# Row projection: row tiles turned ahead of keys, a fifth row tile split early, query transposes spread over three steps

### What does this kernel compute?

```python
def gat_layer(x, W, adj):
    proj = x @ W
    Wh, Ws = jnp.split(proj, 2, axis=-1)
    scores = Wh @ Ws.T
    a = jax.nn.softmax(scores, axis=-1) * adj
    return jax.nn.leaky_relu(a @ Wh + x, 0.01)

y = x
for l in range(2):
    y = gat_layer(y, W_stack[l], adj)
x = layernorm(x + y)
xw = maximum(sign(x), 0) @ sign(weight).T
x = layernorm(x + relu(adj @ xw))
```

### What was edited?

`FILL` is 5 where `RING` was 4: five row tiles are split before `evict_ready`, the fifth in layer 0 by ScalarE after its last square and by VectorE inside `scale_layer`, and in layer 1 in the fifth window after the attention's last. In layer 0, ScalarE takes the squares of rows 2 and 3 over from VectorE and makes them before W is split, and the scales of those tiles are made before W's low halves. The split of tile 2 is moved between W's two sides. On the SyncE queue both row tiles of a pair are transposed ahead of the keys of three pairs before. `make_rows` waits for the one eviction that frees its bank, not for those of the whole pair. In the attention the three query transposes of the next pair are issued in steps 2, 3 and 4, not all in step 2, and near the end the loads of `adj16` are moved by a window.

```diff
--- before.py
+++ after.py
@@ -219,7 +219,7 @@
 STEPS = 7
 WIDE = 6
 LAG = 3
-RING, X_RING = 4, 3
+RING, X_RING, FILL = 4, 3, 5
 LAST_ROWS = ((0, 1, 2, 3, 4), (4, 6, 7, 9, 10), (10, 12, 13, 15, 16))
 ADJ_RING, HALF_RING = 3, 3
 CAST_ROWS = 32
@@ -400,6 +400,8 @@
 
     def scale_layer(dve):
         dve.reduce_max(facts[:, 5:6], norms2[:], AX_X).then_inc(norm_peak, 1)
+        if layer == 0:
+            x_lo_half(dve, 4)
         dve.wait_ge(norm_all, layer + 1)
         chain.link(top_over_root(dve, facts[:, 11:12], facts[:, 6:7], facts[:, 20:21]))
         chain.link(dve.tensor_tensor(facts[:, 7:8], facts[:, 11:12], facts[:, 3:4], ALU.mult))
@@ -623,16 +625,14 @@
                 load_x(sp, i)
             turn_x(sp, 3)
         for i in range(J):
+            if 2 * i >= RING:
+                turn_x(sp, 2 * i)
+                turn_x(sp, 2 * i + 1)
+            if layer > 0 and i + 4 < J:
+                load_x(sp, i + 4)
             if i >= 3:
                 turn_keys(sp, i - 3)
-            if layer > 0 and i + 4 < J:
-                load_x(sp, i + 4)
-            if 2 * i >= RING:
-                turn_x(sp, 2 * i)
-            if i >= 3:
                 store_sums(sp, i - 3)
-            if 2 * i >= RING:
-                turn_x(sp, 2 * i + 1)
             if i >= J - 3:
                 turn_first_queries(sp, i - J + 3)
         turn_keys(sp, J - 3)
@@ -679,7 +679,7 @@
                            scale=scales[:, W_SCALE:W_SCALE + 1]).then_inc(w_hi, 1)
 
         def square_rows(t):
-            n = t if t < 2 else 2 + (t - FIRST) // 2
+            n = t if t < FIRST else FIRST + (t - FIRST) // 2
             act.wait_ge(load_sem(t // 2), landed_load(t // 2))
             if n >= 8:
                 act.wait_ge(squared, n - 7)
@@ -691,21 +691,25 @@
             square_rows(1)
             x_hi_half(act, 0)
             x_hi_half(act, 1)
+            square_rows(2)
+            square_rows(3)
             act.wait_ge(w_scale_ready, layer + 1)
             for side in (0, 1):
                 for c in range(DC):
                     halve_w(c, cols_of(side))
-            x_hi_half(act, 2)
+                if side == 0:
+                    x_hi_half(act, 2)
             square_rows(FIRST)
             x_hi_half(act, 3)
             for t in range(FIRST + 2, T, 2):
                 square_rows(t)
+            x_hi_half(act, 4)
         act.wait_ge(evict_ready, layer + 1)
         for i in range(last_pair):
             for two in (0, 1):
                 copy_rows(act, 2 * i + two, 0)
-                if 2 * i + RING + two < T:
-                    x_hi_half(act, 2 * i + RING + two)
+                if 2 * i + FILL + two < T:
+                    x_hi_half(act, 2 * i + FILL + two)
                 if i >= 1:
                     (keys_hi_half, sums_hi_half)[two](act, i - 1)
                 copy_rows(act, 2 * i + two, 1)
@@ -742,24 +746,23 @@
             peak_of_pieces(dve)
             x_lo_half(dve, 1)
             scale_w(dve)
+            dve.wait_ge(squared, FIRST)
+            scale_rows(dve, slice(2, FIRST))
             for side in (0, 1):
                 for c in range(DC):
                     lo_w(c, side)
-            square_rows(2)
-            square_rows(3)
-            scale_rows(dve, slice(2, FIRST))
             x_lo_half(dve, 2)
             square_rows(FIRST + 1)
             x_lo_half(dve, 3)
             for t in range(FIRST + 3, T, 2):
                 square_rows(t)
-            dve.wait_ge(squared, 2 + (T - FIRST) // 2)
+            dve.wait_ge(squared, FIRST + (T - FIRST) // 2)
         scale_rows(dve, slice(early, T))
         scale_layer(dve)
         for i in range(last_pair):
             for two in (0, 1):
-                if 2 * i + RING + two < T:
-                    x_lo_half(dve, 2 * i + RING + two)
+                if 2 * i + FILL + two < T:
+                    x_lo_half(dve, 2 * i + FILL + two)
                 if i >= 1:
                     (keys_lo_half, sums_lo_half)[two](dve, i - 1)
             begin_query_sums(dve, i)
@@ -769,7 +772,7 @@
         def make_rows(t, side):
             i, two = t // 2, t % 2
             if i >= 2:
-                pe.wait_ge(rows_copied, 4 * (first_pair + i - 1))
+                pe.wait_ge(rows_copied, 4 * (first_pair + i - 2) + 2 * two + side + 1)
             elif layer > 0 and (two, side) == (1, 1):
                 pe.wait_ge(accumulated, earlier_units - 1 + i)
             out = row_bank(t, side)
@@ -1067,9 +1070,11 @@
                 sp.wait_ge(signs_made, max(q, 1) + 1)
                 sp.dma_start_transpose(signs_t[:, :, q * P:(q + 1) * P],
                                        sign_rows[:, q * D:(q + 1) * D]).then_inc(signs_turned, 16)
-            if step == (5 if i == 0 else 2) and i + 1 < J:
+            if i == 0 and step == 5:
                 for n in range(3):
                     turn_queries(sp, i + 1, n)
+            if i >= 1 and 2 <= step < 5 and i + 1 < J:
+                turn_queries(sp, i + 1, step - 2)
             if 1 <= i <= J and step == 0:
                 load_x(i - 1)
             if last_layer:
@@ -1085,8 +1090,13 @@
                 ending = w - (windows - STEPS)
                 if 2 <= ending < 5:
                     binary["load_products"](sp, ending - 2)
-                elif 5 <= ending < 9:
-                    binary["load_adj16"](sp, ending - 5)
+                elif ending == 5:
+                    binary["load_adj16"](sp, 0)
+                elif ending == 7:
+                    binary["load_adj16"](sp, 1)
+                    binary["load_adj16"](sp, 2)
+                elif ending == 8:
+                    binary["load_adj16"](sp, 3)
                 elif ending in (12, 13):
                     binary["load_adj16"](sp, 2 * ending - 20)
                     binary["load_adj16"](sp, 2 * ending - 19)
@@ -1304,9 +1314,8 @@
                 act.wait_ge(sums_stored, 16 * (first_pair + J))
             if ahead and pieces <= piece_windows.get(w - 1, -1):
                 ahead["piece_hi"](act, piece_windows[w - 1] - pieces)
-            if ahead and w == windows:
-                for t in range(RING):
-                    ahead["x_hi_half"](act, t)
+            if ahead and 0 <= w - windows < FILL:
+                ahead["x_hi_half"](act, w - windows)
 
     def pool_program(pool):
         casts = sum(casts_of(before, layers, J) for before in range(layer))
@@ -1515,7 +1524,7 @@
                     ahead["scale_w"](dve)
                 if w == windows - 2:
                     ahead["scale_early_rows"](dve)
-                if 0 <= w - windows < RING:
+                if 0 <= w - windows < FILL:
                     ahead["x_lo_half"](dve, w - windows)
             if 0 <= w - LAG < windows:
                 accumulate(w - LAG, 1)
```

### Where does the old version spend its time?

How to read it: one execution, slowest core, us unless ns; L and a number is a source line. 1 busy time by engine, 2 the same in 40 slices (tenths; PEclk the granted TensorE clock), 3 DMA queues, 4 the chain that set the end, 5 groups by cost and what they waited for, 6 DMA issues and landing times.

```text
span 2144.3 us, 38748 instructions
## 1 busy us (share of the span) xinstructions
PE 2107.6 (98%) x13286; PEld 1298.1 (61%) x13286; DVE 1589.1 (74%) x4060; ACT 909.6 (42%) x2047; POOL 687.0 (32%) x623
## 2 busy tenths in 40 slices
PE   6999999999999999999999999999999999999998
PEld 2446666666666666664446666666666666666444
DVE  7987877788877788876886776776767766767455
ACT  5765344444444444443765443344434434434000
POOL 2863223332223333322663332333233323322000
PEclk9999999999999999999999999999999999999999
DMA  7998877788988787777999978778878878788994
GB/s 217 213 223 156 178 160 159 156 151 163 174 157 159 156 169 158 159 143 168 242 218 191 188 159 171 167 160 173 164 159 175 157 171 180 151 168 189 256 301 132
DMA packets 779671, 380.19 MB, mean 177 GB/s; under 512 B 642896, under 2 KB 701648, under 8 KB 777808
## 3 DMA queue, kind: packets, MB, share of 16 engines
q1 hardware_dynamic: 768656, 342.02, 73.8%
q0 software_dynamic: 3328, 22.16, 7.4%
q10 hardware_dynamic: 7488, 13.50, 1.8%
HBM read 206.24 MB, written 59.11 MB: 124 GB/s over the span
## 4 chain that ended last, share of the span: by engine, by line
PE 93%; DVE 2%; DMA 2%; issue 1%; ACT 1%; POOL 0%; SPq 0%; ACTq 0%; DVEq 0%; POOLq 0%
PE banks L1157 40%; PE banks L1126 33%; PE banks L783 9%; PE banks L1667 7%; PE banks L1135 3%; PE banks L1115 1%; DMA probs_t_a<-halves_a 1%; PE banks L605 1%; DMA x_t_p<-x_p 0%; ACT key_rows_p L533 0%; PE banks L1703 0%; DVE w_p L725 0%; DMA x_mid<-x_rows_a 0%; DMA values<-x_mid 0%; DVE facts_p L731 0%
## 5 line engine op out<-in xcount | busy, mean ns | idle before, releaser
L1157 PE MATMUL banks<-values,probs_t_a 128*128 128x512 f16 x4056 | 957.8, 379 | 2.2 <-DMA probs_t_a<-halves_a 1.7
L1323 POOL TENSOR_TENSOR row_a<-row_a,adj_rows_a 128x512 f32<-128x512 f32 (+1 forms) x364 | 460.2, 1282 | 1149.7 <-ACT row_a L1245 1148.8
L1157 PEld LDWEIGHTS banks<-values,probs_t_a 128*128 128x128 f16 x4056 | 396.8, 98 | 374.1 <-issue 2.2
L1237 ACT ACTIVATE row_a<-banks 128x256 f32<-128x256 f32 x468 | 178.1, 380 | 648.4 <-PE banks L1126 640.3
L1126 PE MATMUL banks<-keys_t,q_even_a 128*128 128x256 f16 x3528 | 431.0, 273 | 1.8 <-DVE peaks_a L1340 1.1
L1385 DVE SCALAR_TENSOR_TENSOR halves_a<-row_a,halves_a 128x512 f16<-128x512 f32 (+1 forms) x364 | 270.0, 742 | 202.4 <-ACT halves_a L1260 199.9
L1126 PEld LDWEIGHTS banks<-keys_t,q_even_a 128*128 128x128 f16 x3528 | 343.9, 98 | 102.5 <-DVE peaks_a L1340 4.9
L1126 PE MATMUL banks<-keys_t,q_odd_a 128*128 128x256 f16 x3024 | 369.2, 273 | 1.4 <-ACT row_a L1237 1.1
L1245 ACT ACTIVATE row_a<-row_a,shift_a,scales 128x512 f32<-128x512 f32 (+1 forms) x364 | 281.2, 774 | 168.1 <-DVE shift_a L1375 168.1
L1126 PEld LDWEIGHTS banks<-keys_t,q_odd_a 128*128 128x128 f16 x3024 | 294.8, 98 | 87.3 <-DVE peaks_a L1340 3.3
L1407 DVE SCALAR_TENSOR_TENSOR acc_a<-acc_a,factor_a,banks 128x512 f32<-128x512 f32 x312 | 232.9, 747 | 116.6 <-PE banks L1157 110.0
(11 more groups left out here) (141 smaller groups left out, 1486.8 us busy)
## 6 DMA issues: line engine op xcount, KB each, us to landing
adj_rows_a<-adj_rows SPq DMA_DIRECT2D x312, 256.0 KB, 3.2
adj_t<-adj_blocks POOLq DMA_DIRECT2D x104, 208.0 KB, 4.1
keys_t<-adj_t SPq DMA_DIRECT2D x26, 832.0 KB, 7.4
x_rows_a<-x_rows SPq DMA_DIRECT2D x52, 256.0 KB, 3.4
s_rows<-sum_rows_p SPq DMA_DIRECT2D x24, 512.0 KB, 3.2
values<-x_rows SPq DMA_DIRECT2D x13, 512.0 KB, 5.4
adj_rows_a<-adj_rows SPq DMA_DIRECT2D x52, 128.0 KB, 2.4
x_mid<-x_rows_a SPq DMA_DIRECT2D x26, 256.0 KB, 3.1
```

The lines of the kernel that those rows point to most:

```text
L1157: last = pe.matmul(out_bank(u), probs_t[:, turned_slot(w), u, ph * tiles + j, :], values[:, 4 * step_of(w) + j, vh, :], start=(j == 0 and ...
L1237: act.activation(quarter(w, u, odd), as_quarter(bank(w, SET_A)), ACT.Copy).then_inc(scores_copied, 1)
L1323: pool.tensor_tensor(piece, piece, adj_rows[:, n % ADJ_RING, 0:width(w)], ALU.mult).then_inc(masked, 1)
```

### How fast was the old version?

| what | before |
| --- | --- |
| time, median of 3 (range) | 2146.76 us (2142.83 to 2148.19) |
| the profiled execution, its span | 2146.4 us, 2144.3 us |
| TensorE busy in the span | 2107.6 us, 98% |
| VectorE, ScalarE, GpSimd busy | 1589.1 us, 909.6 us, 687.0 us |
| share of TensorE in the chain that ended last | 93% |
| TensorE matmuls of the projection (L783) | 254.5 us in 1152, mean 384 ns |
| granted TensorE clock, 55 to 80 us (projection of layer 0) | 1.00 |
| granted TensorE clock, 1030 to 1060 us (projection of layer 1) | 0.94 |

### Faster or slower?

Run time stayed within half a per cent, down by 0.20%.

| what | before | after |
| --- | --- | --- |
| time, median of 21 (range) | 2146.49 us (2142.83 to 2149.99) | 2142.49 us (2138.76 to 2146.30) |
| ratio of the times, 95% interval | | 0.9980 (0.9974 to 0.9985) |
| the profiled execution, its span | 2146.4 us, 2144.3 us | 2141.31 us, 2139.4 us |
| TensorE busy | 2107.6 us | 2105.0 us |

A forecast was written before the change was run, and what follows sets the result against it. TensorE was taken to bound the kernel, busy 2107.6 of 2144.3 us. Waits of 8.5 us less 1, plus 2.7 for the clock, made 10.2; less about 1 for later keys, some 9 us of gain: 2137.5 us, range 2132 to 2144.

The forecast's parts named there:

- The waits that were to go: In both layers' projections, TensorE's four waits for transposed row tiles, 8.5 us in all, would go but for up to 1 us.
- The clock's term: In layer 1's projection, slow matmuls behind the wait for tile 6 would regain full clock, giving 2.7 us.
- the prediction's sum, before its deduction: Both projections: 8.5 us of waits less 1, plus 2.7 for the clock, is 10.2 us, before about 1 us for later keys.
- the price at the hand-over: At the hand-over to the attention, keys transposed later may hold ScalarE's evictions for about 1 us.
- The strongest way to no gain: Keys' transposes hold ScalarE until TensorE waits for banks, 0.5 us in some 20 pairs: 2147 us; within 0.3% had 0.29.
- the order and the fifth early tile as two gains: Projections: tile 6 turned ahead of keys ends waits of 2.35 and 3.34 us; five early tiles most of tile 4's 2.23.
- The attention and the end: The attention's query transposes and the last loads feed a TensorE that hardly waits for them: no gain given.

### Why was the prediction wrong?

**The waits that were to go, went.** The prediction took 7.5 of the 8.5 us that TensorE had waited for transposed row tiles. Of these waits 1.3 us are left, in one wait for tile 2 (0.6 us before), whose transpose the change leaves behind the loads of other rows. By the middle of layer 0's projection the changed kernel was 5.1 us ahead.

**The clock's term was right.** The prediction took 2.7 us for slow matmuls behind a wait. Before, a wait of 3.3 us in layer 1 was followed by nine matmuls that took 4.02 us, and from 1030 to 1060 us the granted clock was 0.94 of the full 2.4 GHz, so some of it at the lower level, 1.2 GHz. After the change it is 1.00 there, TensorE having been busy throughout, and the 576 matmuls of that projection take 124.5 us without a gap. With both terms the kernel was 10.7 us ahead in the middle of layer 1's projection, where the prediction's sum, before its deduction, had 10.2. The two projections alone had given more, 5.1 and 6.3 us; 0.6 us had gone in between.

**The step that failed is the price at the hand-over.** The prediction had the mechanism, keys that are transposed later and hold ScalarE's evictions when the attention begins, and put about 1 us on it. In layer 1 it was 5.9 us: a wait of 4.6 us for ScalarE, where it had been 0.3 us, and slow matmuls behind it. The twelve matmuls that follow the wait took 2.10 us, where the same twelve took 1.47 us behind a short wait, and the granted clock from 1060 to 1124 us was 0.98. Nearly all that layer 1's projection had gained was gone there. In layer 0 1.0 us went at the same place, but 0.9 of it in a wait for VectorE.

**Why: with TensorE at full pace, the SyncE queue with its transposes, in the order that the change gives them, is as slow as TensorE and starts later.** After the change the queue took 10.29 us per pair of row tiles, and TensorE, without its waits, 10.36. The keys start some 26 us behind TensorE, as the first evictions wait for the norms of all rows, and at that pace this lag isn't worked off. Before, TensorE's own wait and slow clock, some 6 us, let the queue and ScalarE catch up: ScalarE waited 22.7 us for TensorE in that projection. Afterwards it waited 24.6 us for key transposes instead, and TensorE came to the attention before ScalarE had evicted the last rows. What shows it: with six sevenths of the low key transposes of nine pairs left out in layer 1, and nothing else altered, the keys of pairs 1 to 6 came 9.4 us apart in place of 10.2, the hand-over wait fell from 4.6 to 0.3 us, and the kernel took 2138.38 us against 2149.23 before the change, 10.8 us less, where the change itself took 4.0 less. The order bears on it as well: with the same transposes, one row tile ahead of the keys and one behind, the wait was 0.8 us. With a second buffer for the key rows of three early pairs, ScalarE's key waits fell from 24.6 to 8.9 us, but it then waited 14.7 us for stores that stand in the same queue, the hand-over wait was 5.8 us, and the time 2143.49 us. So it is the work of the transposes in their order, and not, in those pairs, the buffer.

**The strongest way to no gain was half right.** The prediction's main rival had the keys' transposes holding ScalarE in every pair until TensorE waits for free banks. ScalarE was held, but TensorE didn't wait for banks in the projection, and the lag was paid at once at the hand-over. The banks hold two pairs, and TensorE now waits for one eviction in place of four, which would hide the lag so long; neither was tested by itself. With the change's order alone, four early tiles and the old bank wait, TensorE did wait for banks, and the kernel took 2181.51 us.

**Order counts, but as an agreement.** I had taken the order and the fifth early tile as two gains to be added. The order alone made the kernel 34 us slower, and all of the change but the order, the fifth tile with it, 13 us (2160.07 us): a queue that turns things in another order than ScalarE makes them waits at its head, with the ring of three split tiles or the one key buffer behind it. With one tile ahead of the keys and one behind, layer 1 gained 4.1 us where the change gained 0.6, but layer 0 gained 1.9 us less, as TensorE waited for tiles there, and the time was the same (2142.26 us).

**The attention and the end gave little, as put.** The prediction gave them nothing. A wait of 1.7 us for probabilities at the end of the attention is gone, and TensorE was 7.3 us ahead as the last stage began. It then waited 2.3 us for the last sign bits, which VectorE's chain makes and which came only 4.9 us sooner. That is where the profiled execution ended, 4.9 us ahead.

**What is still open** is whether the queue's issuing or the DMA engines behind it set the 10.3 us. The engines were 90% busy or more nearly throughout (1028 to 1110 us), which points to them, and shorter transposes relieve both. Moving loads and stores to another queue would tell, and wasn't tried. The Trainium skill, in "DMA: Bandwidth & Descriptors" (section "Latency and other measured facts"), gives 261 GB/s as the effective rate of a DMA transpose whose middle dimension is not contiguous. The trace of the changed kernel has 233 GB/s for that stretch, loads and stores among it, which doesn't contradict it and doesn't settle it.

### What carries over to other kernels?

Before you add up waits that a change removes, look for what those waits were hiding: find the next slowest path, what it can do per step (here 10.29 us per pair in a DMA queue, against 10.36 us of matmuls) and how far it lags, for the slack between them bounds what the change can bring. Its pace in the trace before can mislead, as it was kept waiting there (10.39 us per pair, with ScalarE waiting for TensorE). A better sign was there: in the projection of layer 1 the packets of that queue already took 110.2% of the time of sixteen engines before the change, against 73.8% over the whole span. A ring of buffers can move the price to the next point where engines must meet, so look for it there, and compare two traces by the start of the same matmul, which shows where a gain is made and where it goes. The order of a shared queue must agree with the order in which its sources are made.

### What did the runs show of the hardware?

A wait of TensorE costs more than its length when the granted clock falls behind it. Before the change, waits of 2.2 and 2.4 us were followed by matmuls at their usual pace (34 of 512 columns in 7.51 us), and after 3.3 us nine took 4.02 us; after 5.8 us, with the second key buffer, twelve of 256 columns took 2.72 us in place of 1.47. The length of the wait alone doesn't tell: with the changed order alone, the granted clock was 0.61 in the 4.3 us behind a wait of 2.06 us, and 1.00 in the 10.5 us behind one of 2.98 us (48 matmuls in 10.52 us, the usual).

I had also not expected that issuing a DMA could take the queue so long: the transpose of half a pair's keys took 1.3 to 1.7 us to issue where the queue had been idle before it, and up to 3.9 us with others in flight (median 2.3 us in the projection of layer 1 after the change).
